# Linear attention with a modulated output: the order of batch 1's k product and batch 0's y products

**Profiler page.** One profiled execution on the slowest core, in us unless ns is written; L12 is line 12 of the kernel. 1 busy time (PEld: TensorE's weight loads), 2 busy tenths in 40 slices (PEclk: granted clock), 3 DMA queues, 4 the chain that ended last, 5 costly groups with the idle time before them and its releaser, 6 DMA issues.

```text
span 829.5 us, 13718 instructions
## 1 busy us (share of the span) xinstructions
PE 784.2 (95%) x4761; PEld 402.2 (48%) x4761; DVE 716.8 (86%) x1332; ACT 540.2 (65%) x1232; POOL 479.8 (58%) x510
## 2 busy tenths in 40 slices
PE   4989888999999999999999999999999999999976
PEld 4445444454545545454454545445454545554442
DVE  5798999989899898988989898898889888987884
ACT  4478767576857667585757758675775868584651
POOL 1273766566555555755565565656656575556831
PEclk9999999999999999999999999999999999999998
DMA  9745668666777676656777866666877685483725
GB/s 321 267 85 120 168 115 178 124 161 148 114 166 154 168 142 172 128 139 149 142 163 147 171 128 153 144 130 166 152 167 128 154 149 123 112 163 77 128 52 152
DMA packets 292557, 122.71 MB, mean 148 GB/s; under 512 B 267820, under 2 KB 268536, under 8 KB 292488
## 3 DMA queue, kind: packets, MB, share of 16 engines
q1 hardware_dynamic: 292352, 121.74, 66.5%
q10 hardware_dynamic: 136, 0.10, 0.1%
HBM read 38.90 MB, written 16.84 MB: 67 GB/s over the span
## 4 chain that ended last, share of the span: by engine, by line
PE 69%; DVE 18%; ACT 5%; issue 3%; DMA 3%; POOL 2%; SPq 0%; POOLq 0%; DVEq 0%; ACTq 0%
PE bank L1165 67%; DVE yhat L896 2%; DVE v_lo L889 2%; ACT q L600 1%; DVE x_stats L715 1%; DVE y_stats L955 1%; DVE kT L871 1%; PE bank L1238 1%; DVE yhat L950 1%; DVE q_max L908 1%; DVE q L905 1%; DMA qT<-kq_split 1%; DVE h L900 1%; DVE q_bias L910 1%; DMA xin<-in_x 1%
## 5 line engine op out<-in xcount | busy, mean ns | idle before, releaser
L1165 PE MATMUL bank<-wo_hi,hT 128*128 128x512 f16 x512 | 157.4, 383 | 6.9 <-DMA hT<-xh_split 5.8
L1165 PE MATMUL bank<-wv_hi,xT 128*128 128x512 f16 x512 | 156.1, 381 | 2.5 <-DVE yhat L950 2.5
L1165 PE MATMUL bank<-wq_hi,xT 128*128 128x512 f16 x512 | 155.7, 379 | 1.7 <-POOL wq_lo L425 1.6
L600 ACT ACTIVATE q<-q,q_bias 128x64 f32<-128x64 f32 x512 | 128.7, 334 | 23.9 <-DVE q_bias L910 23.5
L1165 PE MATMUL bank<-xT,wk_hi 128*128 128x512 f16 x480 | 142.8, 379 | 0.0
L418 POOL TENSOR_TENSOR kq_split<-q,kq_split 128x512 f16<-128x512 f32 x64 | 74.3, 1161 | 106.6 <-ACT kq_split L602 106.5
L406 POOL TENSOR_TENSOR yhat<-yhat,mod_all 128x512 f32<-128x512 f32 x60 | 88.9, 1492 | 54.4 <-DVE yhat L896 54.4
L410 POOL TENSOR_TENSOR xh_split<-h,xh_split 128x512 f16<-128x512 f32 x64 | 80.0, 1260 | 55.2 <-ACT xh_split L575 55.2
L414 POOL TENSOR_TENSOR kq_split<-kT,kq_split 128x512 f16<-128x512 f32 x64 | 80.3, 1263 | 34.3 <-ACT kq_split L587 34.0
L556 ACT ACTIVATE yhat<-yhat,y_off,y_rstd 128x512 f32<-128x512 f32 x64 | 46.9, 803 | 80.8 <-POOL y_off L395 80.8
L1165 PE MATMUL bank<-wo_lo,hT 128*128 128x512 f16 x256 | 98.2, 384 | 0.0
(11 more groups left out here) (180 smaller groups left out, 1572.6 us busy)
## 6 DMA issues: line engine op xcount, KB each, us to landing
xin<-in_x SPq DMA_DIRECT2D x15, 1024.0 KB, 5.8
out<-xin SPq DMA_DIRECT2D x15, 1024.0 KB, 5.0
mod_all<-mod_rows_scratch SPq DMA_DIRECT2D x16, 512.0 KB, 4.2
mask_raw<-in_mask_BxSx_fk SPq DMA_DIRECT2D x16, 256.0 KB, 5.7
xin<-in_L_cond_W_emb SPq DMA_DIRECT2D x2, 1024.0 KB, 13.9
xin<-in_x SPq DMA_DIRECT2D x4, 256.0 KB, 4.4
h<-in_L_cond_Wk SPq DMA_DIRECT2D x4, 256.0 KB, 6.1
q<-in_L_cond_Wv SPq DMA_DIRECT2D x1, 1024.0 KB, 8.5
```

The lines of the kernel that those rows point to most:

```text
L600: nc.scalar.activation(head, head, ACT.Exp, bias=q_bias[:, t, e:e + 1]).then_inc(qexp_ready, 1)
L1165: last = nc.tensor.matmul(dst, left, right, start=(n == 0), stop=(n == len(pairs) - 1))
```

**Starting point.**

| what | value |
|---|---|
| time, median of 3 runs | 832.83 us (830.2 to 835.94) |
| the profiled execution, its own time | 831.27 us |
| its span | 829.5 us |
| TensorE matmuls busy | 784.2 us (95%) |
| DVE busy | 716.8 us (86%) |
| ScalarE busy | 540.2 us (65%) |
| GpSimd busy | 479.8 us (58%) |
| chain that ended last | TensorE 69%, DVE 18%, ScalarE 5%, issue 3%, DMA 3%, GpSimd 2% |

**Computes.**

```python
xn = _ln(x, ln_w, ln_b)
q = xn @ Wq + bq
k = xn @ Wk + bk + (1.0 - src_mask) * -1000000.0
q = jax.nn.softmax(q.reshape(b, t, h, dh), axis=-1)
k = jax.nn.softmax(k.reshape(b, t, h, dh), axis=1)
v = ((xn @ Wv + bv) * src_mask).reshape(b, t, h, dh)
att = jnp.einsum('bnhd,bnhl->bhdl', k, v)
y = jnp.einsum('bnhd,bhdl->bnhl', q, att).reshape(b, t, d)
emb_out = (jax.nn.silu(emb) @ W_emb + b_emb)[:, None, :]
scale, shift = jnp.split(emb_out, 2, axis=2)
hh = _ln(y, ln2_w, ln2_b) * (1.0 + scale) + shift
hh = jax.nn.silu(hh) @ W_out + b_out
return x + hh
```

**Change tried.** TensorE issues the four y products of batch 0 ahead of the k product of batch 1, not behind it. DVE evicts y of batch 0, takes its statistics and moments ahead of the scaling of h and of the evictions of k of batch 1, not behind them. The lists of ScalarE, GpSimd and the DMA queue stay.

```diff
@@ -1011,6 +1011,13 @@
                 for t in range(NT):
                     x_statistics(2, t)
                 x_moments(2)
+                dve.wait_ge(qinv_ready, 1)
+                for t in range(NT):
+                    y_out(0, t)
+                for t in range(NT):
+                    y_statistics(0, t)
+                for t in range(NT):
+                    y_moment(0, t)
                 h_scaling()
                 k_out(1, 0)
                 k_out(1, 1)
@@ -1018,13 +1025,6 @@
                 k_out(1, 2)
                 k_out(1, 3)
                 k_biases(1, 1)
-                dve.wait_ge(qinv_ready, 1)
-                for t in range(NT):
-                    y_out(0, t)
-                for t in range(NT):
-                    y_statistics(0, t)
-                for t in range(NT):
-                    y_moment(0, t)
 
             def second_body():
                 v_out(1, 0)
@@ -1347,10 +1347,10 @@
                 q_product(0, 3)
                 top_spreading("mod")
                 attention_products(0)
+                pe.wait_ge(attlo_ready, 2)
+                for t in range(NT):
+                    y_product(0, t)
                 k_products(1)
-                pe.wait_ge(attlo_ready, 2)
-                for t in range(NT):
-                    y_product(0, t)
```

More of the change, by code:

```diff
@@ L1349, in first_body @@
                 attention_products(0)
-                k_products(1)
                 pe.wait_ge(attlo_ready, 2)
@@ L1353, in first_body @@
                     y_product(0, t)
+                k_products(1)
             def body(i):
```

**Forecast.** TensorE, DVE and the k chain were taken to set the pace in turn, TensorE in steady batches. 3 us (k chain) plus 0.9 (clock), less a little slack, made plus 3.5 us: 836.3 us, range 831.5 to 841.

**Outcome.** Change in run time: +0.65%.

The changed kernel takes 836.78 us (median of 14 runs), the kernel before 832.62 us (14 runs). The ratio of the two is 1.0065 with a 95% interval of 1.0041 to 1.0088: slower by 0.65%, or 5.4 us (3.4 to 7.3 us by the interval). The two medians alone are 4.2 us apart. The profiled execution of the changed kernel has a span of 833.9 us against 829.5.

A forecast was written before the change was run, and what follows sets the result against it.

The forecast's parts named there:

- The two idle times: TensorE in batch 0's y product: idle about 2.5 us for DVE's att_lo, then about 3.3 us for q's last quarter.
- the transpose of the last q quarter: Ahead of the last y quarter: q part finished by GpSimd at 77.8 us, its transpose estimated to land at 80.0.
- The clock: TensorE's granted clock: old 1.7 us loss goes, new idle times may slow the k product; half of a further 1.7 us.
- The k chain: From batch 1's last k bias through exps, casts and k_low (5.2 us) and y's root (3.3 us): 3 us later.
- the last k bias: DVE's last bias of batch 1's k, about 1.1 us after the k product: at 92.2 us instead of 86.9.
- y's offset: Batch 0's y offset, behind y's root: ready at 100.7 us instead of 97.8, delaying scaling, silu and v_low by 3 us.
- the root: GpSimd's root for batch 0's y, behind its k_low of batch 1: 3.3 us long.
- the later v product: TensorE's v product behind batch 1's k product: starts at 91.1 us instead of 87.56, 3.5 us later.
- The other side: Rival: k chain has slack; only 2.54 us idle and 1.7 us slow clock count, giving 829 us; no own chance given.

**Why the prediction was right, and where it was off.**

The prediction was 836.3 us, 3.5 us slower, in a range of 831.5 to 841; the time was 836.78 us, and the ratio to the kernel before gives 5.4 us, with an interval of 3.4 to 7.3 that just holds the forecast. The steps are judged below by a distance within the profiled executions, from one mark to another: DVE's reciprocal of batch 0's k sums and that of batch 3's, 146.36 us apart before and 152.55 after. Each is one execution.

**Main cause.** The changed order puts batch 1's k product behind a wait for batch 0's last q quarter. Before, TensorE worked through the 10.4 us of k while that quarter was exponentiated, split and transposed; after, it stood idle for 3.28 us, and the slow clock behind the gaps made what followed longer. With the last y quarter reading the third q quarter instead, so that nothing waits for the fourth, and all else as changed, the ratio was 1.0012 instead of 1.0065, and 5.1 of the 6.2 us between the marks were back. The kernel before is not odd at this place: in the other batches TensorE works off the output product of the batch before between attention and y, which gives q time to be transposed (in batch 1 of the kernel before the waits for it are 0.85, 0.58 and 0.35 us). Batch 0 has no such product, and batch 1's k product stood in for it.

**The two idle times.** Forecast about 2.5 and about 3.3 us, measured 2.53 and 3.28. Right, but the second by luck of two errors: the transpose of the last q quarter was guessed to land at 80.0, and took 3.04 us on the chain of waits, to 80.61 in an execution that was 0.28 us ahead, so 0.9 us later than forecast; and the three y quarters ahead of it, at half speed from 75.2 us on, ended about 1 us later as well.

**The clock.** This is the term that was too small. The forecast counted half of 1.7 us for a slow k product. The last y quarter took 1.26 us instead of 0.68, and k 12.11 instead of 10.36, 2.3 us in all; with the gaps filled by idle matmuls both had their full speed, and the distance between the marks shrank by 2.06 us. The time of the kernel does not show it (ratio 1.0058 against 1.0065), and by batch 15 only 0.75 us was left, so what the clock cost at the end is open. The granted clock was 0.76 and 0.73 in the windows of 70 to 80 and 80 to 90 us, between the two levels of 1.2 and 2.4 GHz, where the kernel before had 1.00 and 0.91. By the Trainium skill, "TensorE: Matmul & The Clock Gate", section "What's actually happening", the array's clock has these two states, the low one after idling and the high one after sustained work. The trace agrees on the two speeds: the same 128-column matmuls follow each other in 0.107 us from 75.2 us on and in 0.056 us before. The low clock set in among the y matmuls, 1 us after the idle time of 2.53 us had ended.

**The k chain.** Forecast: the last k bias at 92.2, and from there 8.5 us to y's offset. Measured: 95.4 and 8.4 us. The chain was right and its start late by the transpose and the clock. That its length came out was luck in part: from the bias to the root it took 5.7 us and not 5.2, as three low parts of k stood behind the last bias and not two, and the root itself took 2.7 and not 3.3. 3 us forecast for y's offset, plus 0.9 for the transpose, 0.6 for the y quarter and 1.75 for k make 6.25, and 6.2 were measured between the marks.

**Which path carries it.** The forecast took its 3 us from the k chain alone, and named the later v product (3.5 us) only beside it. With y's root and normalising taken ahead of the k chain, only 1.3 us came back (152.55 to 151.27); by DVE's timeline the v product, 6.5 us late as well, held its list to nearly the same time. Both paths hang on the late k product, so the sum was not hurt by it, but a repair of the k chain alone would have disappointed. DVE's part of the change costs too where TensorE keeps its old order: then the ratio was 1.0052, as DVE stood 3.31 us waiting for y while quarters of k stood ready, and k's last bias came 22.8 us behind the first mark instead of 16.1. The same order of DVE's cost only 1.1 us where nothing waited for the last q quarter. With TensorE's part alone the ratio was 1.0072. The two costs do not add up (4.2 and 5.5 us against 6.2 for both): either delay lies ahead of the same k bias (24.2 us behind the mark with TensorE's part alone, 24.8 with both), and they overlap.

**The other side.** Had the k chain had slack, 829 us was named. There was none: y's offset late by 5.95 us became 5.93 us at the next reciprocal. Some of it was given back only later, 0.6 us by batch 15 and 0.9 us in the tail of the profiled executions; that was not followed up.

**What to carry to other kernels.**

An exception in an otherwise regular schedule may hold the place of work that is missing there: before making the first iteration like the others, ask what fills TensorE in the others while its next input is made, and whether the first iteration has it. Price an idle time on TensorE with the slow matmuls behind it, here 3.28 us of waiting plus 2.3 us of half speed, and check at the end of the kernel what is left of it. And when a late producer feeds two chains of nearly equal length, repair the producer: to shorten one chain won 1.3 of 6.2 us, to take the wait off the producer won 5.1.

**What was not expected of the hardware.**

DVE's subtraction of two 128x512 operands took 0.68 us alone and 1.55 to 1.64 us while GpSimd subtracted beside it, and GpSimd's took 1.15 us alone and up to 1.60. In the kernel with DVE's part alone all four of DVE's were so slow, 6.24 us against 2.49 where GpSimd was idle. By the Trainium skill, "SBUF — State Buffer", section "Who interferes with whom", such a DVE instruction, with both inputs in SBUF, shares a port with GpSimd's reads under an exclusive lock, so that one waits for the other. The durations fit in direction: both engines slow down, DVE's to 1.6 us, somewhat below the sum of the two alone, 1.83. With GpSimd's four low parts of k cut from 512 columns to 16, DVE's four subtractions that make the low parts of x fell from 4.77 to 2.55 us. It helps to explain the kernel with TensorE's part alone: there the v product started 1.4 us later and yet the distance shrank, from 152.55 to 151.90, as these four subtractions no longer met GpSimd's (2.3 us won) and the wait of 1.16 us for the normalised y was gone.
